# A first slice of scan coefficients of 16 steps instead of 32, and one pair sum moved behind the statistics

## What was changed

The pair sum of pair 1 of pass 1 moves from ahead of the statistics of half 0 to behind their first 17 instructions, and the four pair sums there stand seven instructions apart instead of three sums nine apart. The first slice of coefficients and matrices covers 16 steps instead of 32; the other 112 steps instead of 96, seven slices of 16, are made beside the scan. Pair sums 5 to 10 come after every eighth of the remaining slice instructions instead of every sixth, as there are 48 of these instead of 38. The number of pair sums and of scan instructions stays the same.

```diff
-            run(place_1, index(1), copies(0, 20, NS), pair_gates(1), slot_sums(1), copies(1, 0, 2))
+            run(place_1, index(1), copies(0, 20, NS), pair_gates(1), slot_sums(1), copies(1, 0, 1))
             norm_0 = chain(first_norm(0), normalised(0, PASSES, 1))
             advance(norm_0, 17)
-            run_beside(copies(1, 2, 5), norm_0, 9)
-            run(norm_0, coefficients(0, 0, 32), matrices(0, 0, 32))
+            run_beside(copies(1, 1, 5), norm_0, 7)
+            run(norm_0, coefficients(0, 0, 16), matrices(0, 0, 16))
 
             steps_0 = scan(0)
-            rest_0 = slices(0, 32, TH, coefficients, matrices)
+            rest_0 = slices(0, 16, TH, coefficients, matrices)
             for _ in range(22):
                 advance(rest_0, 1)
                 advance(steps_0, 1)
-            run_beside(both(rest_0, copies(1, 5, 11), 6), steps_0, 1)
+            run_beside(both(rest_0, copies(1, 5, 11), 8), steps_0, 1)
             run_beside(copies(1, 11, NS), steps_0, 7)
             advance(steps_0, 24)
             run_beside(first_norm(1), steps_0, 1, 2)
```

## What the kernel has to compute

```python
x = x + 0.5 * ffn(layernorm(x), ...)      # 8 experts, hidden 512, each token goes to its argmax expert
x = x + attn(layernorm(x), ...)
x = x + 0.5 * ffn(layernorm(x), ...)      # the same weights

def attn(u, W_omega, b_omega, W_zeta, b_zeta, W_B, b_B, C, D_mat):
    omega = clip(softplus(u @ W_omega.T + b_omega), 0.0001, 100)
    zeta = sigmoid(u @ W_zeta.T + b_zeta)
    A = omega * omega
    S = 1.0 / (1.0 + DT * DT * A)
    d = 1.0 - zeta
    F = u @ W_B.T + b_B
    def step(x, inp):                      # 256 times, one after the other
        A_t, S_t, d_t, F_t = inp
        z, y = x[:, :M], x[:, M:]
        z_new = d_t * (S_t * z - DT * A_t * S_t * y)
        y_new = d_t * (DT * S_t * z + S_t * y)
        x_new = concatenate([z_new, y_new]) + F_t
        return (x_new, x_new)
    ...
    return xs @ C.T + u @ D_mat.T
```

## Baseline

| | before |
|---|---|
| time, median of 3 runs | 411.29 us (409.98 to 411.3) |
| time of the profiled execution | 410.37 us |
| its span | 407.6 us |
| mean granted clock of TensorE in it | 0.866 |
| busy: TensorE, VectorE, ScalarE, GpSimd | 317.3, 278.0, 212.2, 135.5 us |
| scan, product L1256, 256 instructions: busy, idle before | 47.8, 4.7 us |
| scan, sum L1260, 256 instructions: busy, idle before | 51.3, 4.0 us |
| TensorE begins the product of pair 12 of pass 1 (L628) | 156.70 us |
| last pair sum of pass 1 begins (L1162) | 179.68 us |
| statistics of half 1 begin (L920) | 187.15 us |
| TensorE begins the transposes ahead of the residual sums of half 0 (L697) | 219.79 us |
| VectorE begins the residual sums of half 0 (L1271) | 222.72 us |

### Its profile

The page is one execution under the profiler, slowest core; times in us unless marked ns, Lnnn a source line. Parts: engine busy times, 40 slices in busy tenths (PEclk is TensorE's granted clock), DMA queues, the critical chain, the costliest instruction groups (busy, mean ns, idle before and its releaser), DMA issues.

```text
span 407.6 us, 9576 instructions
## 1 busy us (share of the span) xinstructions
PE 317.3 (78%) x2638; PEld 252.1 (62%) x2638; DVE 278.0 (68%) x1355; ACT 212.2 (52%) x583; POOL 135.5 (33%) x159
## 2 busy tenths in 40 slices
PE   5503999988858799993496478289998978999990
PEld 4502999976743388961234272177876868899880
DVE  4996685364494999789889979987866986211110
ACT  2731677246537866521761068145742286677550
POOL 2005726127750014440000000275030053777641
PEclk9999999798875999997579557779999859999996
DMA  6996314002630001113000301233000313321110
GB/s 207 314 343 170 111 49 130 22 21 72 183 91 0 1 8 37 34 33 103 1 2 0 92 13 40 78 104 92 3 27 14 104 53 93 105 85 54 47 40 13
DMA packets 29312, 30.47 MB, mean 75 GB/s; under 512 B 4048, under 2 KB 24784, under 8 KB 29008
## 3 DMA queue, kind: packets, MB, share of 16 engines
q1 hardware_dynamic: 24144, 17.28, 13.8%
q0 software_dynamic: 5120, 12.59, 10.3%
HBM read 17.27 MB, written 12.58 MB: 73 GB/s over the span
## 4 chain that ended last, share of the span: by engine, by line
PE 50%; DVE 26%; issue 6%; DMA 5%; SPq 5%; ACT 4%; DVEq 1%; POOL 0%; POOLq 0%; ACTq 0%
PE y_ps L632 20%; PE h_ps L617 5%; DVE state L1260 5%; PE h_ps L619 5%; PE h_ps L618 4%; DVE step_pf L1256 4%; PE shared L670 3%; PE y_ps L628 3%; DVE stats L920 3%; PE shared L683 3%; DMA x_rows<-xhl 2%; PE shared L522 2%; SPq L360 2%; DVE fetched L1162 2%; PE h_ps L548 2%
## 5 line engine op out<-in xcount | busy, mean ns | idle before, releaser
L798 ACT ACTIVATE hT<-h_ps,b 128x128 f32<-128x128 f32 x368 | 105.0, 368 | 64.2 <-PE h_ps L619 63.9
L632 PE MATMUL y_ps<-w,hT 128*128 (+1 forms) x736 | 111.8, 297 | 0.8 <-ACT hT L798 0.8
L632 PEld LDWEIGHTS y_ps<-w,hT 128*128 128x128 f32 x736 | 93.9, 200 | 7.5 <-issue 0.8
L617 PE MATMUL h_ps<-xT,w 128*128 (+1 forms) x368 | 73.7, 230 | 5.4 <-ACT xT L788 3.3
L619 PE MATMUL h_ps<-xT,w 128*128 (+1 forms) x368 | 74.2, 231 | 0.0
L618 PE MATMUL h_ps<-xT,w 128*128 (+1 forms) x368 | 73.8, 230 | 0.0
L455 POOL DMA_INDIRECT fetched<-x_rows,from_row x32 | 30.6, 955 | 90.8 <-DMA x_rows<-xhl 80.8
L1260 DVE TENSOR_REDUCE state<-step_pf 128x16 f32<-128x48 f32 x256 | 51.3, 200 | 4.0
L1256 DVE TENSOR_TENSOR step_pf<-step_m,state 128x32 f32<-128x32 f32 x256 | 47.8, 187 | 4.7
L617 PEld LDWEIGHTS h_ps<-xT,w 128*128 (+1 forms) x368 | 38.3, 104 | 9.4 <-issue 5.4
L788 ACT ACTIVATE xT<-xT_ps 128x256 f16<-128x256 f16 x64 | 24.3, 384 | 28.9 <-PE xT_ps L601 15.6
(11 more groups left out here) (139 smaller groups left out, 525.8 us busy)
## 6 DMA issues: line engine op xcount, KB each, us to landing
x_rows<-x SPq DMA_DIRECT2D x16, 256.0 KB, 2.8
x_rows<-xhl SPq DMA_DIRECT2D x16, 256.0 KB, 2.4
x<-x_in SPq DMA_DIRECT2D x8, 256.0 KB, 4.9
step_pf<-w_in SPq DMA_DIRECT2D x1, 2048.0 KB, 11.7
w<-w_in SPq DMA_DIRECT2D x1, 2048.0 KB, 10.3
x<-new_rows SPq DMA_DIRECT2D x8, 256.0 KB, 4.1
fetched<-x_rows,from_row POOLq DMA_INDIRECT x32, 2.8
out_w<-out_w_in SPq DMA_DIRECT2D x1, 256.0 KB, 8.7
```

The lines of the kernel that those rows point to most:

```text
L617: pe.matmul(o, high, x_high, start=True, stop=False)
L632: ins = pe.matmul(y_ps[i % 2][:, 0:D], hT[i % 2][:, c * P:(c + 1) * P], flat[:, bass.ds(e * F + c * D, D)], start=False, stop=(c == FC - 1))
L798: act.activation(hT[i % 2][:, c * P:(c + 1) * P], h_ps[i % 2][:, c * P:(c + 1) * P], ACT.Gelu, bias=b1[:, bass.ds(e * FC + c, 1)], scale=1 ...
```

## Measured

New time over old: 1.0034, so close to no change.

The changed kernel is slightly slower: 411.72 us against 410.51 us for the kernel before, medians of 18 runs each, 1.21 us apart, ratio 1.0034 with a 95% interval of 1.0022 to 1.0046. The forecast was a small gain, with 0.67 for a change within 0.5%; the time lies in the range that was given, and the direction is wrong. The mean clock does not explain it: TensorE's granted clock is on average 0.880 over these 18 runs of the changed kernel and 0.878 over 29 runs of the kernel before. Pairs are counted from 0 and sums from 1, so the eleventh pair sum is that of pair 10.

A forecast was written before the change was run, and what follows sets the result against it. VectorE's program order was taken as the limit, except where it waits for TensorE or ScalarE. Two savings of 0.7 us, ideally 1.4 us, less later pair sums, left 0.8 us: 411.29 to 410.5 us, range 408.8 to 412.5 us.

The forecast's parts named there:

- a small gain: Whole kernel: 410.5 us predicted from 411.29 us; faster by over 0.5% 0.18, within 0.5% 0.67, slower by over 0.5% 0.15.
- The moved pair sum: Front of pass 1: 1.80 us of waiting ahead of the statistics avoided, of which 0.7 us counted as saved.
- The shorter first slice: VectorE, half 0's coefficients: 4.94 us becomes 3.1 us alone plus 1.15 us beside the scan, saving 0.7 us.
- The delay of the pair sums: Pass 1 beside the scan: wider spacing makes later sums, stores and second half's statistics about 1.3 us later.
- The eleventh sum: Pass 1 beside the scan: pair sum at 156.21 before would come at about 157.9.
- TensorE's stall: Pass 1: TensorE wanted the eleventh sum at 156.7, so it stalls about 1.9 us there.
- The exchange with the scan: Behind half 1's coefficients: scan tail ten instructions (2.35 us) shorter, so the first scan ends about 1.0 us earlier.
- The slack of TensorE's path: TensorE's path to the residual sums: comes 1.3 us later and eats its slack of nearly 2 us.
- The forecast's way to slower: Late second-half statistics, not VectorE's work, set the next pass; whole 1.3 us reaches the end: 412.6 us. No own chance.
- 0.8 us of the gain: Whole kernel: part of the ideal 1.4 us kept after the delays, 411.29 - 0.8 = 410.5 us.

## Review

### Why the forecast direction was wrong

The main cause of the loss: the ten instructions of the additional slice, made beside ten scan instructions, and the wider spacing stand ahead of twelve of pass 1's pair sums. That delays the last of them by 3.12 us (179.68 to 182.80 us): 3.5 us for the ten and ten less 1.8 us won on the first slice, 0.58 us at the front, and the rest in waits. With it come later the loads of the second half's rows, its statistics, and its coefficients (208.46 to 211.57 us). Ten scan instructions are done earlier in exchange, which gives back only 1.90 us behind the coefficients (the way from there to the residual sums falls from 14.26 to 12.36 us). What is left, 1.21 us, reaches the end: the profiled span grows by 1.3 us, the time by 0.34%. Seen as VectorE's time from the statistics of half 0 to the residual sums, the loss is idle time: busy are 97.94 us before and 97.96 us after, idle 14.70 and 15.81 us. With the pair sums after every sixth or fifth slice instruction, busy stayed at 97.99 and 97.97 us and idle rose to 17.72 and 16.53 us.

- **The moved pair sum was forecast to save 0.7 us and cost 0.4 to 0.6 us.** This is the first step of the forecast that failed. VectorE's wait of 1.80 us ahead of that sum was read as its price. But the statistics behind it need the rows of the first half, and their load landed at about 110.0 us, when the sum ended too (110.02 us). With the sum out of the way, the statistics waited for the load instead and began at 110.16 instead of 110.08 us. The sum had been free where it stood. Moved behind 17 instructions, it held TensorE's product of pair 3 up for 1.03 us, and VectorE waited 0.35 us for a product ahead of the fifth sum, which began at 116.88 us, where the forecast had counted on its product at about 115.6 us; the coefficients came at 128.66 instead of 128.08 us. With this move alone VectorE had the same 0.35 us of waiting, the coefficients came 0.37 us later, counted from the statistics, and the time was 1.0003 of before, which is no difference that can be measured. The Trainium skill, on the page "PSUM — Partial Sum Buffer", section "Engine vs sequencer instructions", says that VectorE's queue is strictly first in, first out; the trace agrees, as the statistics never start ahead of a pair sum that waits.

- **The shorter first slice was right in its own length, not in what it saves in all.** Forecast were 3.1 us for 16 steps alone and 1.15 us for the slice beside the scan. The first took 131.78 - 128.66 = 3.12 us, against 4.94 us for 32 steps. So up to the scan 1.82 us are won, and 1.15 us for the slice beside the scan leave 0.7 us. But with the slices alone changed, VectorE's busy time from the statistics to the residual sums fell by only 0.33 us (97.94 to 97.61 us), as the ten scan instructions that the slice took along gave back less than their 2.35 us (below).

- **The delay of the pair sums was seen, but sized at 1.3 us instead of 3.1 us.** This is the term that turned the sign. The eleventh sum was forecast at 157.9 us and began at 159.61 us. Of the 1.7 us that were missing, 1.3 us are the front (0.58 us lost instead of 0.7 us won), and the idle 0.67 us ahead of the ninth sum, at 152.71 us, more than covers the rest. There VectorE had to load expert numbers from memory into registers (0.60 us), which before had stood behind a reciprocal of 0.95 us and showed no idle time. TensorE's stall was put at 1.9 us, for pair 12 alone, though a sum that begins at 157.9 us and takes 0.35 us ends 1.55 us after 156.7; it is 0.66 + 1.45 + 1.27 = 3.38 us, at pairs 10 to 12. No working led from these to the 1.3 us. The stall then made VectorE wait in turn, 0.62 us ahead of the sixteenth sum, against 0.26 us before. In waits of 0.15 us and more, VectorE idles 4.19 us between the first slice and half 1's coefficients, where it idled 3.00 us before. This 1.19 us and the 0.58 us at the front outweigh what is saved.

- **The exchange with the scan was right in kind, a little too large.** Ten scan instructions fewer behind the coefficients were put at 2.35 us, 0.47 us for each step of two, and gave 1.90 us. Eight of the ten had stood alone behind half 1's first slice, where they took 1.76 us (213.67 to 215.43 us in the kernel before). The other two had stood inside it, between coefficient instructions, where a scan instruction costs next to nothing: that slice took 5.21 us with nine of them before, 5.08 us with seven after the change, and 4.97 us with none in the run whose later sums stood nine scan instructions apart. So the scan of half 0 ended 0.32 us later (its last instruction at 215.62 instead of 215.30 us) and not about 1.0 us earlier. Three further runs show that this is the ledger that counts. With only the slices changed, the coefficients came 2.47 us later and the residual sums 0.51 us later, and the time was 1.0026 of before. With the old kernel's later sums nine scan instructions apart instead of seven, and nothing else, the coefficients came 5.20 us later and the time was 1.0095. With the changed kernel's sums after every fifth slice instruction, TensorE never waited beside the scan and the coefficients came as early as before; but eight scan instructions more stood behind them than before, the residual sums came 1.86 us later, and the time was 1.0037. So neither late sums alone nor the number of instructions alone explains the loss. The spacing could not mend it either: with the shorter first slice and the moved pair sum, sums after every eighth, sixth and fifth slice instruction gave 1.0034, 1.0036 and 1.0037.

- **The slack of TensorE's path was not the limit.** TensorE's transposes for the residual sums moved by the full 3.13 us (219.79 to 222.92 us), yet VectorE took the residual sums 1.21 us later. From the coefficients of half 1 on, VectorE had no wait of 0.05 us or more until then, in both kernels. The slack, put at nearly 2 us, was 2.93 us (219.79 to 222.72 us), of which 1.01 us were left.

- **The forecast's way to slower named the second half's late statistics, and 412.6 us.** The place was right and the time near, but the amount was made differently: 3.11 us late, less 1.90 us given back, instead of 1.3 us that pass through whole. That the two come out nearly alike is luck, and so is the nearness of the time. The forecast itself kept 0.8 us of the gain without a working, and its start, 411.29 us, was the median of three runs, 0.8 us above that of 18.

What stays open: TensorE's granted clock. In the changed kernel with sums after every sixth slice instruction it was 0.76 from 162 to 168 us, behind three short waits of TensorE and another idle 0.71 us; in the changed kernel itself the waits were longer and the clock in the same stage stayed at 1.00 from 144 to 190 us. How much of that run's 1.0036 is clock and how much is order was not separated. The 0.67 us of the register load was read from the trace and not tried by itself.

### What to carry to other kernels

When a serial recurrence fills an engine beside the work of another pass, count two things at the point where the next stage's chain starts: when its last condition is met, and how much of the recurrence is still left behind the chain. Moving work from one side to the other is an exchange and seldom free; here ten scan instructions done earlier gave back 1.90 us, and the next chain began 3.11 us later. Look also at where the instructions to be done earlier stood: alone, eight of them took 1.76 us; between coefficient instructions nine of them took 0.24 us. And before an instruction is moved out of a wait, look for the next instruction's own condition: here the two were met within 0.1 us of each other, and taking one away saved nothing.

### What the runs showed of the hardware that was not expected

- A load of expert numbers into VectorE's registers can be hidden or bare, depending on its length and on what was queued ahead. Ahead of the seventeenth sum it took 1.17 us before and 1.11 us after, and left VectorE idle for 1.23 and 1.16 us behind scan instructions of 0.2 us; ahead of the ninth it took 0.60 us in both and left 0.67 us after the change and nothing before, when a reciprocal of 0.95 us stood in front. VectorE's 12 loads took 594 ns at the least and 604 ns in the median in the changed kernel. The Trainium skill, on the page "DMA: Bandwidth & Descriptors", section "Latency and other measured facts", gives about 600 ns as the floor of such a load, and this trace agrees.
- A scan instruction between two coefficient instructions can cost nothing: from the first to the second instruction of half 1's first slice are 0.46 us with it and without it. Nine of them lengthen that slice from 4.97 to 5.21 us, while eight alone take 1.76 us.
- Three waits of 0.29, 0.24 and 0.77 us and an idle 0.71 us on TensorE were followed by a stretch with a granted clock of 0.76 in one kernel, and three waits of 0.66, 1.45 and 1.27 us by none in another.
